# Splits of the FFN scales and zero-point products: from VectorE to ScalarE and GpSimd, with new orders on all engines

## What was changed

- `scale_parts` of VectorE (five operations of 128x168 in a row) is replaced by three Copy activations on ScalarE (`scale_part(0)` to `(2)`) and two subtractions on GpSimd (`scale_rest(0)`, `(1)`), each at a place of its own in the engine's list.
- `zero_terms` of VectorE (three operations of 128x168) is replaced by a conversion, a product and a subtraction on GpSimd and a Copy on ScalarE. The minus sign, formerly in the product, is now in the `pick` matrix (-1.0 where it was 1.0). An f32 tile `zqf` is new.
- The call lists of PE, ACT, DVE and POOL are reordered throughout, most moves being by one to four places. On PE, `item(0, 2)` now precedes `steps(0)`. The loads' list on SP keeps its order.

```diff
     zq = sb("zq", [P, ZG + ZD], I32)
+    zqf = sb("zqf", [P, ZG + ZD])
     zsc = sb("zsc", [P, ZG + ZD])
...
             def store_scales():
-                sp.wait_ge(S["dve_ss"], 1)
+                sp.wait_ge(S["act_ss"], 3)
...
                     store_scales()
-                    sp.wait_ge(S["dve_zs"], 3)
+                    sp.wait_ge(S["pool_zs"], 2)
...
+            hid_tokens(2, 2)
             item(3, 4)
-            hid_tokens(2, 4)
-            y_diag(1, 1)
-            item(3, 5)
             decay_logs(2, 0)
-            hid_tokens(2, 5)
             decay_logs(2, 1)
             decay_logs(2, 2)
...
+            def scale_part(i):
+
+                if i == 0:
+                    act.wait_ge(S["ld_ss"], 32)
+                else:
+                    act.wait_ge(S["pool_ss"], i)
+                act.activation(ssp[:, i, :], ssc[:, :], ACT.Copy).then_inc(S["act_ss"], 1)
+
+            def zero_terms_hi():
+
+                act.wait_ge(S["pool_zs"], 1)
+                act.activation(zs_hl[:, 0, :], zsc[:, :], ACT.Copy).then_inc(S["act_zs"], 1)
...
             square_x(1)
             square_x(2)
             square_x(3)
-            split_unit(0)
             h_hi(0)
             h_hi(1)
+            split_unit(0)
             h_hi(2)
             h_hi(3)
             w_dt_hi()
             tap(0, "h0")
             split_unit(1)
-            tap(0, "h1")
             split_unit(2)
...
-            def zero_terms():
-
-                dve.wait_ge(S["ld_zs"], 32)
-                dve.scalar_tensor_tensor(out=zsc[:, :], in0=zq[:, :], scalar=-1.0, in1=zsc[:, :], op0=ALU.mult, op1=ALU.mult
-                                         ).then_inc(S["dve_zs"], 1)
-                dve.wait_ge(S["dve_zs"], 1)
-                dve.tensor_copy(zs_hl[:, 0, :], zsc[:, :]).then_inc(S["dve_zs"], 1)
-                dve.wait_ge(S["dve_zs"], 2)
-                dve.tensor_tensor(zs_hl[:, 1, :], zsc[:, :], zs_hl[:, 0, :], ALU.subtract).then_inc(S["dve_zs"], 1)
-
-            def scale_parts():
-
-                dve.wait_ge(S["ld_ss"], 32)
-                link(dve.tensor_copy(ssp[:, 0, :], ssc[:, :]))
-                link(dve.tensor_tensor(ssc[:, :], ssc[:, :], ssp[:, 0, :], ALU.subtract))
-                link(dve.tensor_copy(ssp[:, 1, :], ssc[:, :]))
-                link(dve.tensor_tensor(ssc[:, :], ssc[:, :], ssp[:, 1, :], ALU.subtract))
-                dve.tensor_copy(ssp[:, 2, :], ssc[:, :]).then_inc(S["dve_ss"], 1)
-
...
 
             g5, g6, g7 = G - 3, G - 2, G - 1
             mean_square_x(0)
+            mean_square_x(1)
             x_normed(0)
-            mean_square_x(1)
+            x_normed(1)
             mean_square_x(2)
-            x_normed(1)
+            own_doubled()
+            mean_square_x(3)
             x_normed(2)
-            mean_square_x(3)
...
             conv(2, "B", 3)
+            x2_weighted(1, 4)
+            m_scores(1, 1)
             conv(2, "C", 1)
             conv(2, "C", 2)
             conv(2, "C", 3)
             y_lo(0, 1)
-            scale_parts()
-            m_scores(1, 1)
-            x2_weighted(1, 4)
+            scaled(1)
             conv(2, "h4", 1)
             m_scores(1, 2)
             conv(2, "h4", 2)
-            mean_square(0)
             conv(2, "h4", 3)
...
-            conv(4, "h7", 3)
+            x2_weighted(4, 0)
+            y_state_sum(3, 0)
             own(3, 1)
-            y_state_sum(3, 0)
-            add_out(2)
-            x2_weighted(4, 0)
-            zero_terms()
             gated(3, 0)
             conv(g5, "h0", 1)
+            conv(g5, "h0", 2)
...
                 pool.wait_ge(S["pool_pick"], 1)
-                pool.memset(pick[:, NF - 1::ROWS], 1.0).then_inc(S["pool_pick"], 1)
+                pool.memset(pick[:, NF - 1::ROWS], -1.0).then_inc(S["pool_pick"], 1)
+
+            def scale_rest(i):
+                pool.wait_ge(S["act_ss"], i + 1)
+                pool.tensor_tensor(ssc[:, :], ssc[:, :], ssp[:, i, :], ALU.subtract).then_inc(S["pool_ss"], 1)
+
+            def zero_terms():
+
+                pool.wait_ge(S["ld_zs"], 32)
+                pool.tensor_copy(zqf[:, :], zq[:, :]).then_inc(S["pool_zq"], 1)
+                pool.wait_ge(S["pool_zq"], 1)
+                pool.tensor_tensor(zsc[:, :], zqf[:, :], zsc[:, :], ALU.mult).then_inc(S["pool_zs"], 1)
+
+            def zero_terms_lo():
+                pool.wait_ge(S["act_zs"], 1)
+                pool.tensor_tensor(zs_hl[:, 1, :], zsc[:, :], zs_hl[:, 0, :], ALU.subtract).then_inc(S["pool_zs"], 1)
 
...
             m_lo(2, 0)
+            scale_rest(0)
+            lo("p", 3, 5)
             m_lo(2, 1)
...
             m_lo(3, 0)
-            lo("p", 4, 6)
+            scale_rest(1)
+            zero_terms()
             lo("o", 2, 2)
...
-            m_lo(3, 1)
+            lo("p", 4, 7)
+            zero_terms_lo()
+            m_lo(3, 2)
+            lo("p", g5, 0)
...
+            y_hi(1, 1)
+            scale_part(0)
+            m_hi(2, 0)
...
+            y_hi(2, 0)
+            scale_part(1)
             tap(4, "h3")
...
             hi("p", 4, 8)
+            zero_terms_hi()
             hi("p", 4, 7)
...
-            tap(4, "h6")
+            scale_part(2)
+            m_hi(3, 3)
...
```

More of the change, by code:

```diff
@@ L858, in _ @@
             item(1, 10)
+            hid_tokens(1, 0)
             y_diag(0, 0)
-            hid_tokens(1, 0)
+            hid_tokens(1, 1)
+            item(1, 11)
             y_past(0, 1)
-            item(1, 11)
+            hid_tokens(1, 2)
             item(2, 0)
-            hid_tokens(1, 1)
+            decay_logs(1, 0)
             item(2, 1)
@@ L1388, in _ @@
             hi("p", 0, 8)
+            silu(0, "h1")
+            silu(0, "h2")
+            hi("p", 0, 7)
+            silu(0, "h3")
             tap(0, "h5")
[L1390 to L1394, removed]
             silu_gate(0, 0)
             silu(0, "B")
+            hi("p", 1, 0)
             tap(0, "h6")
@@ L1409, in _ @@
             x2_hi(0, 0)
-            x2_hi(0, 1)
+            split_bc(0)
             tap(1, "h1")
             silu(0, "h7")
-            split_bc(0)
+            hi("p", 1, 4)
+            hi("p", 1, 6)
+            x2_hi(0, 1)
+            tap(1, "h2")
             x2_hi(0, 2)
-            hi("p", 1, 4)
-            tap(1, "h2")
             silu(1, "h0")
+            hi("p", 1, 5)
             tap(1, "h3")
-            silu(1, "h1")
             past_scores_hi(0)
             x2_hi(0, 3)
-            hi("p", 1, 6)
+            hi("p", 1, 8)
@@ L1423, in _ @@
             tap(1, "B")
+            silu(1, "h1")
+            silu(1, "h2")
+            decays(0, 0)
+            tap(1, "C")
             own_hi(0, 0)
[L1425 to L1429, removed]
+            decays(0, 1)
+            hi("p", 1, 7)
+            decays(0, 2)
             x2_hi(0, 4)
-            decays(0, 1)
+            m_hi(0, 0)
             tap(1, "h4")
-            decays(0, 2)
+            tap(1, "h5")
@@ L1449, in _ @@
-            hi("p", 2, 1)
+            split_bc(1)
+            x2_hi(0, 5)
+            silu(1, "h4")
+            silu(1, "h5")
+            x2_hi(1, 0)
+            silu(1, "h6")
+            silu_gate(1, 1)
+            m_hi(0, 3)
             hi("o", 0, 1)
[L1451 to L1454, removed]
             hi("p", 2, 3)
[L1456 to L1460, removed]
@@ L1461, in _ @@
-            hi("p", 2, 2)
-            tap(2, "h1")
             silu(1, "h7")
             x2_hi(1, 1)
+            hi("p", 2, 2)
+            tap(2, "h0")
+            tap(2, "h1")
             hi("o", 0, 0)
+            x2_hi(1, 2)
             y_hi(0, 0)
             tap(2, "h2")
-            silu(2, "h0")
             past_scores_hi(1)
-            x2_hi(1, 2)
             decays(1, 0)
+            hi("p", 2, 4)
             decays(1, 1)
             tap(2, "h3")
+            ffn_hi(0)
+            tap(2, "B")
@@ L1474, in _ @@
             m_hi(1, 0)
-            hi("p", 2, 4)
-            tap(2, "B")
             hi("p", 2, 6)
+            y_hi(0, 1)
             hi("o", 0, 2)
+            tap(2, "C")
+            square(0)
             decays(1, 2)
-            y_hi(0, 1)
-            tap(2, "C")
             hi("o", 0, 3)
+            m_hi(1, 1)
             decays(1, 3)
+            tap(2, "h4")
             hi("p", 2, 5)
-            tap(2, "h4")
-            square(0)
+            x2_hi(1, 3)
             tap(2, "h5")
+            x2_hi(1, 4)
@@ L1488, in _ @@
+            silu(2, "h0")
             hi("p", 2, 8)
+            silu(2, "h1")
             own_hi(1, 0)
+            silu_gate(2, 0)
+            own_hi(1, 1)
             hi("p", 2, 7)
+            silu(2, "h2")
+            silu(2, "h3")
+            tap(2, "h6")
             hi("p", 3, 0)
-            m_hi(1, 1)
-            x2_hi(1, 3)
-            x2_hi(1, 4)
-            silu_gate(2, 0)
-            silu(2, "h1")
-            silu(2, "h2")
-            tap(2, "h6")
-            silu(2, "h3")
```

(241 more changed lines are left out.)

703 lines of the change are left out of this document (338 added, 365 removed).

## What the kernel has to compute

```python
# x: (2, 512, 512).  The reference, shortened; all in f32
h = x * rsqrt(mean(x * x) + EPS) * norm_w
proj = einsum('bsd,od->bso', h, in_proj_w)            # gate 8192, hid 8192, B 1024, C 1024, dt 128
hBC = silu(causal_conv(hBC, conv_w, conv_b))          # 4 taps
dt = softplus(dt + dt_bias)
L = exp(segsum(A * dt))                               # state-space scan in chunks of 128, 128 heads of 64
M = (C B^T) * L
y = M (hid * dt) + C @ earlier_states * exp(A_cs) + Dp * hid
y = group_rmsnorm(y * silu(gate)) * gnorm_w
x1 = layernorm(x + x + einsum('bsd,od->bso', y, out_proj_w))
W = (imatrix - repeat(zeros, 128)) * repeat(scales, 128)   # gate, up, down weights in int4 range
out = layernorm(x1 + (silu(x1 @ gate_proj) * (x1 @ up_proj)) @ down_proj)
```

## Baseline

| core 5 (slowest), us | value |
|---|---|
| span | 455.3 |
| TensorE (PE) matmul busy | 428.0 (94%) |
| VectorE (DVE) busy | 377.9 (83%) |
| ScalarE (ACT) busy | 368.3 (81%) |
| GpSimd (POOL) busy | 368.3 (81%) |
| mean granted TensorE clock | 0.984 |

### Its profile

One profiled execution on the slowest core, in us unless ns is written; L12 is line 12 of the kernel. 1 busy time (PEld: TensorE's weight loads), 2 busy tenths in 40 slices (PEclk: granted clock), 3 DMA queues, 4 the chain that ended last, 5 costly groups with the idle time before them and its releaser, 6 DMA issues.

```text
span 455.3 us, 8548 instructions; the slowest of 8 cores (450.7 to 455.3 us)
## 1 busy us (share of the span) xinstructions
PE 428.0 (94%) x2890; PEld 237.1 (52%) x2890; DVE 377.9 (83%) x634; ACT 368.3 (81%) x594; POOL 368.3 (81%) x247
## 2 busy tenths in 40 slices
PE   2999999999799999999998999999999999869995
PEld 2455554565344645555554545654655555439572
DVE  3479998888977989987799878988898799965884
ACT  4689979889759899989887898999889899723540
POOL 5679785998859968998997899969999999941540
PEclk9999999999799999999999999999999999988999
DMA  8766944366573616655355556346555453263310
GB/s 209 220 187 169 230 134 118 130 201 201 165 211 113 194 41 204 225 173 167 115 186 153 191 180 228 124 127 182 177 157 157 121 181 99 69 202 111 126 64 23
DMA packets 24378, 71.32 MB, mean 157 GB/s; under 512 B 6147, under 2 KB 6957, under 8 KB 24336
## 3 DMA queue, kind: packets, MB, share of 16 engines
q1 hardware_dynamic: 24336, 70.78, 51.3%
HBM read 70.09 MB, written 0.67 MB: 155 GB/s over the span
## 4 chain that ended last, share of the span: by engine, by line
PE 69%; DVE 18%; issue 7%; ACT 2%; POOL 2%; POOLq 0%; DVEq 0%; ACTq 0%
PE bank L481 19%; PE bank L482 19%; PE bank L483 19%; PE bank L603 5%; DVE hid L1881 5%; DVE x2f L1928 1%; DVE wst L2036 1%; PE bank L650 1%; PE bank L495 1%; DVE yhl L2009 1%; PE bank L499 1%; PE bank L502 1%; PE bank L732 1%; PE bank L578 1%; DVE bank L1984 1%
## 5 line engine op out<-in xcount | busy, mean ns | idle before, releaser
L2727 POOL TENSOR_TENSOR wr<-wst,wr 128x1024 bf16<-128x1024 f32 x104 | 222.9, 2162 | 14.6 <-ACT wr L1144 14.6
L1881 DVE SCALAR_TENSOR_TENSOR hid<-bank,cparam,hid 128x511 f32<-128x511 f32 (+2 forms) x192 | 141.2, 744 | 29.7 <-ACT hid L1173 26.8
L1144 ACT ACTIVATE wr<-wst 128x1024 bf16<-128x1024 f32 x104 | 107.9, 1051 | 3.0 <-PE bank L483 1.9
L481 PE MATMUL bank<-hT,wr 128*128 128x512 bf16 (+1 forms) x304 | 108.9, 363 | 0.7 <-DVE btmp L1881 0.3
L482 PE MATMUL bank<-hT,wr 128*128 128x512 bf16 (+1 forms) x304 | 109.0, 362 | 0.0
L483 PE MATMUL bank<-hT,wr 128*128 128x512 bf16 (+1 forms) x304 | 108.9, 362 | 0.0
L2743 POOL TENSOR_TENSOR x<-x2f,x 128x512 bf16<-128x512 f32 x48 | 56.6, 1184 | 16.0 <-ACT x L1245 15.9
L1173 ACT ACTIVATE hid<-bank,cparam 128x512 f32<-128x512 f32 x64 | 49.6, 775 | 21.6 <-PE bank L483 17.0
L2734 POOL TENSOR_TENSOR mh<-mf,mh 128x512 bf16<-128x512 f32 x32 | 37.7, 1182 | 14.3 <-ACT mh L1233 14.2
L481 PEld LDWEIGHTS bank<-hT,wr 128*128 128x128 bf16 x304 | 29.7, 98 | 32.7 <-DVE hid L1881 2.7
L483 PEld LDWEIGHTS bank<-hT,wr 128*128 128x128 bf16 x304 | 29.8, 98 | 32.1
(11 more groups left out here) (272 smaller groups left out, 931.9 us busy)
## 6 DMA issues: line engine op xcount, KB each, us to landing
wst<-w_in SPq DMA_DIRECT2D x72, 512.0 KB, 4.4
wst<-w_out SPq DMA_DIRECT2D x32, 512.0 KB, 4.3
fst<-wgu SPq DMA_DIRECT2D x8, 512.0 KB, 6.6
wst<-wgu SPq DMA_DIRECT2D x6, 512.0 KB, 4.6
fw<-sgu SPq DMA_DIRECT2D x4, 512.0 KB, 8.0
wst<-wdn SPq DMA_DIRECT2D x4, 512.0 KB, 4.9
fst<-wdn SPq DMA_DIRECT2D x3, 512.0 KB, 5.0
hid<-x SPq DMA_DIRECT2D x4, 256.0 KB, 4.2
```

The lines of the kernel that those rows point to most:

```text
L481: pe.matmul(out_ap, a_hi, b_hi, start=first, stop=False)
L1144: act.activation(wr[:, 0, n % RS, :], wst[:, r % RW, :], ACT.Copy).then_inc(S["act_Wh"], 1)
L1881: dve.scalar_tensor_tensor(out=o, in0=src, scalar=cparam[:, g, i, 3 - d:4 - d], in1=o, op0=ALU.mult, op1=ALU.add).then_inc(S[("dve_tap1", ...
L2727: pool.tensor_tensor(wr[:, 1, n % RS, :], wst[:, RAW_AT["unit", n] % RW, :], wr[:, 0, n % RS, :], ALU.subtract).then_inc(S["pool_Wl"], 1)
```

## Expected

TensorE, busy for 428.0 of 455.3 us, was taken to bound the kernel. 457.25 - 3.3 - 3.4 - 1.2 = 449.3 us; taking back about a third gave 451.8 us, 8 times in 10 between 446.5 and 457.8.

## Timing with the edit

Run time went down by 0.71%.

The changed kernel took 454.38 us (median of 7 runs, 454.10 to 455.76) against 457.41 us of the kernel before in the same comparison; the ratio is 0.9929, 95% interval 0.9916 to 0.9942, so 3.2 us were gained. Its profiled execution took 454.38 us. The spans of the cores, 450.7 to 455.3 us before, are now 449.9 to 452.1 us. In the experiments further down some executions took 4% longer or more, with a lower granted clock on some cores; the ratios leave them out, the medians do not.

What follows compares the result with a forecast made beforehand.

Steps and rivals of the forecast that it cites:

- The removed idle time: TensorE idle beside VectorE's splitting of the scales near 120 us (3.3 us) and zero terms before 240 us (1.2 us) returns.
- The removed low clock: Granted clock of 0.86, then 0.71, around the splitting of the scales on core 5 recovers, worth 3.4 us.
- The added terms: Four ScalarE Copies and five GpSimd operations of 168 columns: at most 2.5 and 5.9 us, almost none reaching TensorE.
- The take-back: About a third of the summed gain withdrawn for other waits, new orders and clock dips: 449.3 becomes 451.8 us.
- The way to the other side: Two reordered places starve TensorE as at 120 us, 6.7 us each: 462.7 us; slower by over 1% was given 0.08.

## Looking back

### Why the prediction was right in direction, and which of its terms were not

The forecast was 451.8 us with a range of 446.5 to 457.8, from 457.25; 454.38 us were measured. That is a gain of 3.2 us by the ratio, where about 5.4 had been forecast. The outcome lies in the range and on the forecast side, but within 1% of the kernel before, to which the forecast had given 0.34; the 0.58 were on a gain of over 1%.

**The main cause of the gain.** It is the removal of the two blocks of small VectorE operations, not the new orders. With the splits moved and all other calls in their old orders the kernel took 0.9929 of the time before (0.9897 to 0.9961), the very ratio of the full change (0.9916 to 0.9942). With the new orders and the splits left on VectorE it took 1.0134 (1.0102 to 1.0166), that is, longer than before.

**The removed idle time: right.** The forecast put 3.3 us of TensorE idle time near 120 us and 1.2 us near 240 us on the blocks' account. In the changed kernel TensorE is busy for 9.00 of 9.00 us in the first place (5.72 before), and for 3.00 of 3.00 us in the second (1.83 before). The granted clock in the first place and behind it is 1.00 (0.86 and 0.71 before).

**The removed low clock: too large a term.** The forecast took 3.4 us off for the low clock of core 5 near 120 us. Two things are wrong with it. The first is small: on core 5 the clock fell at 120.0 us, while TensorE stood idle until 121.0 us, so some 0.4 us of the term are counted as idle time already; from 121 to 130 us the row gives 9.00 x 0.33 = 3.0 us. The second is large. The time is that of the slowest core, and core 4, whose span was only 0.5 us shorter (454.8 against 455.3), had kept its full clock there. The kernel before, core 5 and then core 4 (stretch, its length, busy us of PE, PEld, DVE, ACT and POOL, granted clock, DMA share, GB/s):

```profile
118.00:121.00 3.00, 0.00 (x0) 0.02 (x1) 2.93 (x6) 2.84 (x5) 0.92 (x1) 0.84 0.69 197
121.00:130.00 9.00, 8.99 (x31) 4.06 (x32) 7.76 (x13) 3.82 (x6) 8.99 (x6) 0.67 0.36 124
...
113.50:122.50 9.00, 5.72 (x31) 2.88 (x29) 8.86 (x11) 8.30 (x13) 6.90 (x5) 1.00 0.70 210
122.50:130.00 7.50, 6.76 (x32) 3.03 (x32) 6.44 (x12) 3.40 (x7) 7.50 (x6) 1.00 0.32 105
```

So this term could bring core 5 about 3 us, but the kernel little more than 0.5 us. Counted that way, an estimate from these rows, the sum before any take-back is 457.25 - 3.3 - 1.2 - 0.5 = 452.3 us, not 449.3. The start of the last gate product on TensorE, with which the projections end, shows the same: it came 7.3 us sooner on core 5, but 4.8 us sooner on the mean of the eight cores (368.9 instead of 373.7).

**The added terms: smaller than their bounds.** The forecast had at most 2.5 us on ScalarE and 5.9 us on GpSimd. A Copy of 168 columns took 0.33 to 0.37 us and a GpSimd subtraction 0.50 us; none of them held TensorE up.

**The take-back: a third of 7.9 us, where 4.7 us were missing.** The 2.5 us that the forecast took back for other waits, new orders and clock dips were an allowance with no row behind it. That the result fell into the range owes as much to this allowance as to the sum. On core 5 the account is: 7.3 us won up to the last gate product, 3.9 us lost from there to the first layer norm (29.2 to 33.1 us), 0.2 us lost in the FFN, 3.2 us left. What the runs showed of the new losses:

- The forecast expected other waits because VectorE stays nearly full. With the move alone, a wait of 2.6 us near 177 us was the largest of them, 2.3 us of it new, against 4.5 us of idle time that the forecast had removed. It stood behind a VectorE subtraction of an FFN unit (128x1024) that took 3.15 us, where it had taken 1.21 us before: it now started just behind a GpSimd operation instead of just ahead of one. So 1.9 of the 2.3 us are a collision of the two engines, as in the block that was removed, and only 0.3 us are an earlier TensorE. With that subtraction left out (a 0.48 us fill with zeros in its place) the ratio went from 0.9929 to 0.9796 (0.9749 to 0.9844), and TensorE was busy for all but 0.2 us from 175 to 200 us on every core, where it had been for 22.1 to 22.4 us. The same omission in the kernel before, where the subtraction was short, gave 1.0002 (0.9976 to 1.0028).
- In the changed kernel TensorE's waits for such VectorE results (the tile `hid`) are 1.6 us in three pieces, 0.9 us the longest, but the new orders added others. At the start ScalarE splits the first weight unit behind two roundings, and TensorE waits 1.7 us for it; putting that one call back brought the last gate product 1.6 us forward.
- Between the last gate product and the first layer norm the changed kernel needs 31.85 us, the kernel before 29.44. TensorE now waits 2.6 us for the tile `yt` (1.3 before), and behind that wait its granted clock falls: from 391 to 396 us to 0.51, which is nearly all 1.2 GHz, on core 5, and to 0.66 to 0.79 on average on the seven others. Core 5 of the changed kernel, in the same columns:

```profile
386.00:391.00 5.00, 2.43 (x32) 1.61 (x30) 4.46 (x11) 4.57 (x10) 5.00 (x3) 0.81 0.15 42
391.00:396.00 5.00, 5.00 (x13) 1.65 (x12) 2.32 (x6) 1.83 (x4) 4.88 (x4) 0.51 0.85 291
```

Core 5 needed 33.1 us there, the seven others 31.6 or 31.7. In the kernel before seven cores kept 1.00 from 388 to 400 us and needed 29.2 to 29.3 us; the one with a dip (core 4, 0.64 from 396 to 400 us) needed 30.9. So at a like dip the changed kernel is 0.7 us longer (31.6 or 31.7 against 30.9), and the other 1.7 of the 2.4 us are that all eight cores have a dip, one of them twice as long, where one had. Cores of one execution show the price of the clock as well: with the first split and the late orders of three engines put back, and with the same 1.5 us wait for `yt` on all of them, the stretch took 30.1 us on two cores that kept 1.00 and 32.5 or 32.6 us on three with 0.77 from 384 to 399 us.

What makes the clock fall on one core and not on another is open. The wait ahead of it goes with it: the clock fell on all 24 cores of the three kernels with the 2.6 us wait (the changed one, the one with the first split put back and the new orders alone), on 13 of 16 cores of the two where its longest piece was 1.5 us, and on 14 of 32 cores of the four with 1.3 us. No run held the clock while it changed the wait.

With the first split and the late orders put back together the kernel took 0.9863 (0.9820 to 0.9907), 452.24 us: by the ratios 3.0 us of the missing 4.7, while the means of the eight cores in its trace show 1.3 us at the start and 0.4 us in the late stretch.

**The way to the other side** (two places starved like that at 120 us, 462.7 us) did not come about in the changed kernel, but the new orders without the move came close to it: 464.07 us, with waits of 3.1, 2.6 and 2.2 us.

### What to carry to other kernels

Read off what a wait costs, and then look for the next place on the same engine: here a wait of 2.6 us stood 57 us behind the removed one. Do not take its block for full because it is busy; compare the durations of its operations with those in the kernel before. One subtraction had gone from 1.21 to 3.15 us, because it now started behind a GpSimd operation and not ahead of it, and that made 1.9 us of the wait. Test such a block by leaving it out in both kernels, and read in both what the omission takes away. Small VectorE operations whose inputs all lie in SBUF are costed by what GpSimd runs beside them, not by their columns. And a saving on the slowest core counts only as far as the next core: a clock dip of 3.4 us was worth little here, as a core without it was 0.5 us behind.

### What was not expected of the hardware

- Five VectorE operations of 128x168, 1.4 us at their short durations, took 6.15 us beside GpSimd subtractions of 2.1 us each; the same 128x1024 subtraction took 1.21 us in the kernel before and 3.15 us after the move alone, where it started 0.08 us behind a GpSimd operation. It goes both ways: in the kernel before, where the VectorE subtraction started 0.18 us ahead, the GpSimd operation beside it took 3.03 us, where others of its kind take 2.1.
- The fill of 128x512 f32 with zeros took 0.48 us in that subtraction's place, with the move and without it.
- With the same waits, the same stretch of the same kernel took from 30.1 to 32.6 us on different cores of one execution, by the granted clock of each.
